# Graph attention with packed adjacency words: smaller units of tiles, independent steps, and a last tile weighed in three portions

### Which function is being tuned?

```python
# x: 8192x256 f32, adj: 8192x8192 int32 (symmetric, with the diagonal; a pair is drawn with chance 0.000244)
h = jnp.maximum(_layernorm(x, axis=-1), 0.0) @ W1 + b1
e = jax.nn.leaky_relu((h @ a1)[:, None] + (h @ a2)[None, :] + b2, 0.2)
attention = jnp.where(adj > 0, e, jnp.float32(-1000000000000.0))
attention = jax.nn.softmax(attention, axis=1)
out = x + jax.nn.elu(attention @ h)
```

### What was edited?

There are 19 units (8, eleven of 4, five of 2, two of 1) in place of 13 (five of 8, four of 4, four of 2). In units below 8 tiles a step's sums stay in one buffer, with the column parts side by side in partition rows, so each step stands alone; a unit of 1 tile picks 24 for its shortlist. Slots are turned one step earlier in TensorE's order, at the end of the step after the unit. The forecast of `tile_steps` has new constants. In the last step ScalarE takes the third signs before it normalises, and VectorE lists and places the last unit ahead of finishing, inverting and weighing earlier tiles. The last tile's rows land under three semaphores (4, 2 and 2 of its 8 transfers), and logits, exponents, weights and matmuls follow portion by portion. The checks are done ahead of the last tile, except that of its own density.

```diff
-UNIT_TILES = (8,) * 5 + (4,) * 4 + (2,) * 4
+UNIT_TILES = (8,) + (4,) * 11 + (2,) * 5 + (1,) * 2
...
-GATHER_STEPS = 0.8
+GATHER_STEPS = 0.85
+INDEX_LAG = 2.3
+ROWS_LAG = -0.6
+SUMS_LAG = 2.05
+PORTIONS = ((0, 4), (4, 6), (6, 8))
...
     def columns(self, j, part):
-        return (part * self.n + j) * PIECE
+        if self.n == OCTET:
+            return j * PIECE
+        return (j * self.split + part) * PIECE
 
     def chunk(self, j, c):
 
-        e = j % 2 * CHUNKS + c
-        part = e // self.n
-        return e % self.n, self.columns(j - j % 2, part), part
+        if self.n == OCTET:
+            return j % 2 * CHUNKS + c, self.columns(j - j % 2, 0), 0
+        return c % self.n, self.columns(j, 2 * (c // self.n)), 2 * (c // self.n)
...
 def tile_steps(units):
 
-    steps, free = [], 0.0
+    steps, summed, free = [], [], 0.0
     for u in units:
-        ready = u.final + 2.6
-        for _ in range(u.n):
-            free = max(free, ready) + GATHER_STEPS
-            steps.append(int(free + 0.2))
-            if u.final == STEPS - 1:
-                steps[-1] = max(STEPS, steps[-1])
-    for t in range(2, len(steps)):
-        steps[t] = max(steps[t], steps[t - 2] + 1)
+        for t in range(u.tile0, u.tile0 + u.n):
+            free = max(free, u.final + INDEX_LAG, summed[t - RING] if t >= RING else 0.0) + GATHER_STEPS
+            step = math.ceil(free + ROWS_LAG)
+            if t >= 2:
+                step = max(step, steps[t - 2] + 1)
+            if u.final == STEPS - 1 or step >= STEPS:
+                step = max(step, STEPS, steps[t - 1] + 1)
+            steps.append(step)
+            summed.append(step + SUMS_LAG)
     return steps
...
+    def shortlists_of(u):
+        return max(1, u.n // 2)
+
+    def short(u):
+        return SHORT if u.n > 1 else SHORT_ALONE
+
+    def shortlists_to(i):
+        return sum(shortlists_of(v) for v in units[:i + 1])
+
+    def portions(t):
+
+        if t < last_tile:
+            return [(t + 1, 0, PAIRS)]
+        return [(t + 1 + n, lo, hi) for n, (lo, hi) in enumerate(PORTIONS)]
...
+                    for n, lo, hi in portions(t):
+                        landed = rows_in[t % RING] if t < last_tile else last_rows_in[n - TILES]
+                        for q in range(lo, hi):
+                            pool.indirect_dma_start(
+                                out=gathered[:, t % RING, q, 0:ROW], out_offset=None, in_=table,
+                                in_offset=bass.IndirectOffsetOnAxis(ap=index[:, t * PAIRS + q:t * PAIRS + q + 1], axis=0),
+                                bounds_check=N - 1, oob_is_err=False).then_inc(landed, 16)
...
-            for k in range(last_step + 1):
+            def exponents_of(k):
+                for t in tiles(k):
+                    exponents(t, t + 1, 0, PAIRS)
+
+            def normalise_of(k):
+                for t in tiles(k):
+                    normalise(t)
+
+            def store_of(k):
+                for t in tiles(k):
+                    store(t)
+
+            for k in range(STEPS):
                 for c in range(CHUNKS):
-                    if k < STEPS:
-                        take_signs(k * CHUNKS + c)
+                    take_signs(k * CHUNKS + c)
                     if k < HEAD:
                         rectify_beside(k * CHUNKS + c)
                     if c == 0:
-                        for t in tiles(k - 1):
-                            exponents(t)
-                    if c == 1:
-                        for t in tiles(k - 2):
-                            normalise(t)
-                    if c == 2:
-                        for t in tiles(k - 3):
-                            store(t)
+                        exponents_of(k - 1)
+                    if c == (2 if k < STEPS - 1 else 3):
+                        normalise_of(k - 2)
+                    if c == 3:
+                        store_of(k - 3)
+            for k in range(STEPS, last_step + 1):
+                exponents_of(k - 1)
+                normalise_of(k - 2)
+                store_of(k - 3)
+            for n, lo, hi in portions(last_tile):
+                exponents(last_tile, n, lo, hi)
+                if lo == 0:
+                    normalise(last_tile - 1)
+            store_of(last_step - 2)
+            store_of(last_step - 1)
+            normalise(last_tile)
+            store(last_tile)
...
             def add_signs(k, c, u):
                 n = k * CHUNKS + c
                 at, _, part = u.chunk(k - u.first, c)
-                rows = slice(part * u.groups, (part + 1) * u.groups)
                 pe.wait_ge(signs_done, n + 1)
                 for h in range(2):
+                    to, ends = sums[k % 2], at == u.n - 1
+                    if u.n == OCTET:
+                        to, rows, lhs = sums[h], slice(0, P), scaled[:, at, :]
+                    elif u.n > 1:
+                        rows, lhs = slice((part + h) * u.groups, (part + h + 1) * u.groups), scaled[:, at, 0:u.groups]
+                    else:
+
+                        rows, lhs = slice(part * u.groups, (part + 2) * u.groups), scaled[:, h, 0:2 * u.groups]
+                        ends = h == 1
                     for s in range(PIECE // SUB):
                         cols = slice(s * SUB, (s + 1) * SUB)
-                        last = nc.tensor.matmul(sums[h][rows, cols], scaled[:, at, 0:u.groups],
-                                                signs[:, n % SIGN_RING, h, cols], start=False, stop=(at == u.n - 1))
+                        last = nc.tensor.matmul(to[rows, cols], lhs, signs[:, n % SIGN_RING, h, cols],
+                                                start=False, stop=ends)
                 last.then_inc(packs_done, 1)
...
             def merge(i):
 
                 u = units[i]
-                pe.wait_ge(shortlisted, (u.final + 1) // 2)
+                pe.wait_ge(shortlisted, shortlists_to(i))
                 if i > 0:
                     pe.wait_ge(index_ready, i)
-                wide = u.n // 2 * SHORT
+                wide = shortlists_of(u) * short(u)
                 for part in range(u.split):
                     last = nc.tensor.matmul(lists_ps[0:u.groups, part * wide:(part + 1) * wide],
                                             ident[:, part * u.groups:(part + 1) * u.groups],
-                                            shortlists[:, 0:u.n // 2, :].rearrange("p o c -> p (o c)"),
+                                            shortlists[:, :, :].rearrange("p o c -> p (o c)")[:, 0:wide],
...
             def weigh(t):
                 q = t % 2
-                pe.wait_ge(weights_ready, GROUP_COLS * (t + 1))
                 if t >= 2:
                     pe.wait_ge(acts_done, t - 1)
-                for i in range(PAIRS):
-                    last = nc.tensor.matmul(out_ps[q], weights[:, q, i, :], gathered[:, t % RING, i, :],
-                                            start=(i == 0), stop=(i == PAIRS - 1))
+                for n, lo, hi in portions(t):
+                    pe.wait_ge(weights_ready, GROUP_COLS * n)
+                    for i in range(lo, hi):
+                        last = nc.tensor.matmul(out_ps[q], weights[:, q, i, :], gathered[:, t % RING, i, :],
+                                                start=(i == 0), stop=(i == PAIRS - 1))
                 last.then_inc(pv_done, 1)
...
+            for k in range(STEPS):
+                u = unit_of_step[k]
+                if u.n < OCTET:
+                    number_columns(k, u)
+                elif k % 2 == 0:
                     for h in range(2):
-                        number_columns(k + h, unit_of_step[k])
+                        number_columns(k + h, u)
                 for c in range(CHUNKS):
-                    if k < STEPS:
-                        add_signs(k, c, unit_of_step[k])
+                    add_signs(k, c, u)
                     if k < HEAD:
                         project(k * CHUNKS + c)
                         if k * CHUNKS + c + 2 < BATCHES:
@@ -665,18 +726,21 @@
                         nc.tensor.transpose(s1_turned, s_cols[:, :, 1], ident[:, :]).then_inc(s1_turned_ready, 1)
                     if k == HEAD and c == CHUNKS - 1:
                         spread_s1(0)
-                    if c == 0 and k - 2 in number and number[k - 2] < len(units) - 1:
-                        turn_slots(number[k - 2])
                     if c == 0 and k - 1 in number and units[number[k - 1]].split > 1:
                         merge(number[k - 1])
                     if c == 1:
                         for t in tiles(k - 1):
                             weigh(t)
-                if k == STEPS:
-                    turn_slots(len(units) - 1)
+                if k - 1 in number:
+                    turn_slots(number[k - 1])
                 for t in tiles(k + 1):
                     if t % OCTET == 0 and t > 0:
                         spread_s1(t // OCTET)
+            merge(len(units) - 1)
```

(166 more changed lines are left out.)

10 lines of the change are left out of this document (4 added, 6 removed).

### Where does the old version spend its time?

One profiled execution on the slowest core, in us unless ns is written; L12 is line 12 of the kernel. 1 busy time (PEld: TensorE's weight loads), 2 busy tenths in 40 slices (PEclk: granted clock), 3 DMA queues, 4 the chain that ended last, 5 costly groups with the idle time before them and its releaser, 6 DMA issues.

```text
span 913.4 us, 10244 instructions
## 1 busy us (share of the span) xinstructions
PE 669.5 (73%) x2613; PEld 396.4 (43%) x2654; DVE 512.2 (56%) x2272; ACT 595.3 (65%) x498; POOL 557.4 (61%) x570
## 2 busy tenths in 40 slices
PE   1887886576877686768777678578787688777674
PEld 1665563143543453435434444345354345334363
DVE  8888666433465147434653356355746266766652
ACT  2666667765768687677676687667676586666311
POOL 3222211677647772777377754777777777777772
PEclk9999998786987888888979889779899788889777
DMA  8999999999999999999999999999999999999331
GB/s 306 381 386 399 399 373 405 406 399 385 387 398 401 401 402 406 402 400 403 408 397 400 402 379 416 402 399 353 408 400 401 402 357 402 401 402 371 101 76 48
DMA packets 77579, 337.12 MB, mean 369 GB/s; under 512 B 16438, under 2 KB 30842, under 8 KB 44752
## 3 DMA queue, kind: packets, MB, share of 16 engines
q1 hardware_dynamic: 39296, 270.68, 74.3%
q0 software_dynamic: 29008, 57.39, 17.8%
q10 hardware_dynamic: 9216, 8.39, 2.7%
HBM read 344.85 MB, written 16.81 MB: 396 GB/s over the span
## 4 chain that ended last, share of the span: by engine, by line
PE 26%; POOL 20%; DVE 20%; issue 17%; DMA 12%; ACT 2%; POOLq 1%; SPq 0%; ACTq 0%; DVEq 0%
POOL gathered L474 20%; PE ps L643 13%; PE ps L603 9%; DVE winners L781 6%; DMA gathered<-table,index 6%; DMA x_sb<-x 4%; PE ps L581 3%; DMA adj_sb<-adj 3%; DVE remaining L791 2%; ACT signs L491 2%; DVE stats L692 1%; DVE shortlists L788 1%; DVE slots L788 1%; DVE gathered L720 1%; DVE exp_out L880 1%
## 5 line engine op out<-in xcount | busy, mean ns | idle before, releaser
L474 POOL DMA_INDIRECT gathered<-table,index x512 | 516.9, 1010 | 222.2 <-issue 165.8
L491 ACT ACTIVATE signs<-adj_sb,below 128x2048 bf16<-128x2048 int32 x256 | 505.5, 1998 | 94.6 <-DMA adj_sb<-adj 94.2
L603 PE MATMUL ps<-signs,scaled 128*128 128x512 bf16 (+2 forms) x996 | 282.7, 428 | 81.0 <-ACT signs L491 78.9
L643 PE MATMUL ps<-gathered,weights 128*128 128x258 f32 x1024 | 269.7, 423 | 14.2 <-DVE weights L863 14.2
L643 PEld LDWEIGHTS ps<-gathered,weights 128*128 128x128 f32 x1024 | 218.5, 216 | 72.0 <-DVE weights L863 19.4
L603 PEld LDWEIGHTS ps<-signs,scaled 128*128 128x128 bf16 (+2 forms) x1024 | 101.8, 109 | 229.1 <-ACT signs L491 108.6
L781 DVE MAX8 winners<-ps 128x8 f32<-128x128 f32 x512 | 104.4, 279 | 91.5 <-PE ps L603 91.2
L592 PE MATMUL ps<-column,column_lhs 128*128 128x512 bf16 x115 | 46.5, 488 | 93.2 <-DVE winners L781 86.5
L844 DVE TENSOR_TENSOR logits<-s_spread,gathered 128x64 f32<-128x64 f32 x64 | 14.4, 225 | 177.9 <-DMA gathered<-table,index 177.7
L524 ACT ACTIVATE relu_out<-ps,recip 128x256 f32<-128x256 f32 x64 | 30.1, 470 | 96.8 <-DVE recip L873 96.6
L462 POOL DMA_DIRECT2D table<-gathered x32 | 22.8, 714 | 96.7 <-DVE s_cols L724 96.7
(11 more groups left out here) (97 smaller groups left out, 393.2 us busy)
## 6 DMA issues: line engine op xcount, KB each, us to landing
adj_sb<-adj SPq DMA_DIRECT2D x256, 1024.0 KB, 13.3
table<-gathered POOLq DMA_DIRECT2D x32, 257.0 KB, 11.8
gathered<-table,index POOLq DMA_INDIRECT x512, 6.1
out<-result ACTq DMA_DIRECT2D x64, 128.0 KB, 7.7
x_sb<-x POOLq DMA_DIRECT2D x13, 512.0 KB, 14.3
x_sb<-x SPq DMA_DIRECT2D x3, 512.0 KB, 7.7
w_ext<-L_gnn_W SPq DMA_DIRECT2D x1, 256.0 KB, 3.8
bound<-L_gnn_a SPq DMA_DIRECT2D x2, 128.0 KB, 6.3
```

What stands on the lines that cost most here:

```text
L474: pool.indirect_dma_start(out=gathered[:, t % RING, q, 0:ROW], out_offset=None, in_=table, in_offset=bass.IndirectOffsetOnAxis(ap=index[:, ...
L491: nc.scalar.activation(signs[:, n % SIGN_RING, :, :], adj_sb[:, n % ADJ_RING, :, :], ACT.Sign, bias=below[:, :]).then_inc(signs_done, 1)
L603: last = nc.tensor.matmul(sums[h][rows, cols], scaled[:, at, 0:u.groups], signs[:, n % SIGN_RING, h, cols], start=False, stop=(at == u.n - 1))
L643: last = nc.tensor.matmul(out_ps[q], weights[:, q, i, :], gathered[:, t % RING, i, :], start=(i == 0), stop=(i == PAIRS - 1))
```

### How fast was the old version?

| what | value |
|---|---|
| time of 3 runs, median (lowest to highest) | 911.91 us (910.59 to 914.14) |
| the profiled execution's own time | 915.23 us |
| its span | 913.4 us |
| busy: TensorE matmul, ScalarE, GpSimd, VectorE | 669.5, 595.3, 557.4, 512.2 us |
| traffic by DMA | 337.12 MB |
| loads of `adj` | 256 of 1024.0 KB |
| gathers | 512, on GpSimd's queue |
| mean granted TensorE clock | 0.87 of full speed |

### Did it help?

About level: a run takes 0.49% more time than it did.

The changed kernel took 918.24 us, the median of 6 runs (916.1 to 921.84), against 913.53 us for the kernel before beside it; the ratio is 1.0049, with a 95% interval of 1.0025 to 1.0073. The forecast was 897 us.

A forecast was written before the change was run, and what follows sets the result against it. The adjacency stream was taken to bound the kernel until about 850 us, then the chain from the last unit's index through gathers and matmuls. 11.5 + 4.3 + 1 - 2, about 15 us less, gave 897 us, between 888 and 908.

The forecast's parts named there:

- The gathers end 11.5 us sooner, near 884.5 us: At the end, on GpSimd: tile 63's gathers end near 884.5 us, where before they ended at 896.0.
- The index of tiles 60 and 61 at about 842 us: Near the stream's end: this index comes one step and a third after the tiles' loads, at about 842 us.
- The big term: GpSimd's last gathers: fed earlier, they end 11.5 us sooner, the largest part of the 15 us.
- Tile 63's index, put at 868 us: Last unit, of one tile: its index is ready by about 868 us, its gathers end near 884.5.
- A last unit of one tile gives a shorter end: Last unit cut to one tile: part of the change meant to end the gathers 11.5 us sooner.
- Portions save 4.3 us: Last tile's matmuls: only 4 of 16 wait for the last rows, so some 4.3 of 6.15 us go.
- Checks ahead of the end save about 1 us: After the last sums: checks done ahead of the end save about 1 us more.
- The stream ends 2 us later: Adjacency stream: it carries about one tile's gathers more before it ends, 2 us at 400 GB/s.
- The other side that I named: Rival, in the stream: six more small units stall it by more than the end gains, about 918 us; slower: 0.04.

The follow-up runs named there:

- the weights first: The changed kernel with the weights of tiles 58 and 59 made ahead of the last unit's list, tile 58 weighed before the last slots' turning: 910.92 us, ratio 0.9948.

### Why was the prediction wrong?

**The main cause.** The change moved the last unit's list and index ahead of the finishing, inverting and weighing of earlier tiles on VectorE. Tile 58's weights were so made at 875.7 us, 14 us after its exponents (861.8), its sums ended near 882, and GpSimd, whose ring holds 4 tiles, could not gather tile 62 before: it stood still for 10.23 us with the index ready since 864.7. The same move alone, in the otherwise unchanged kernel before, brought a wait of 7.9 us and 0.79% more time (0.47 to 1.1%), beside 0.49% (0.25 to 0.73%) for the whole change. Taken back in the changed kernel, it turned the 0.49% into a gain of 0.52% (0.17 to 0.87%), with the wait down to 2.4 us. In both runs TensorE's order moved along with VectorE's: the turn of the last slots, which in the change TensorE reaches early and waits 6.6 us for, stands ahead of tile 58's matmuls. Which of the two orders alone would hold tile 58 back was not run. The Trainium skill, "DVE: scalar operands, raw-bit mode, write accounting and state across instructions", section 5, calls VectorE's queue one in-order queue. The trace agrees, since weights whose inputs were ready at 862.6 us were made only after the last index (874.7).

**Step by step.**

- *The gathers end 11.5 us sooner, near 884.5 us.* This step failed. They ended at 904.9. I let tile 62's gathers follow tile 61's, and looked for the index and for GpSimd's own pace only. The third condition, a free place in the ring, is in the code that the diff leaves as it was (`pv_done`), and in the trace before it never held GpSimd beyond the usual 0.3 us between gathers (3.4 us in 11 pieces), so that I left it out. The diff even has it in the forecast of `tile_steps` (`summed[t - RING]`); my sum gave it nothing. The change moved the one thing it hung on: the list, that I had counted as a gain in latency, is a cost for whatever VectorE owes to a ring.
- *The index of tiles 60 and 61 at about 842 us.* It came at 851.0 (before: 848.7). I put the ends of the steps 12.8 us apart back from the end of the loads, 851 us; but the signs of the last step ended at 855.9 and those of tile 61's step at 830.4, where I had 825.4, and from there to the index it took another 20.6 us, where I had given 16.6. The order of the instructions holds it there: the list was done at 846.2 us, but TensorE turns a unit's slots behind all the additions of the next step (848.4 us), and VectorE places them behind that step's numbers (848.6 to 850.2 us). So even without the wait on the ring tile 62 would have begun at 872.7 us, 2.8 us before the old 875.5. The big term was at best a quarter of what I made it. Tile 63's index, put at 868 us, came at 874.7, but GpSimd needed it only later.
- *A last unit of one tile gives a shorter end.* It gave nothing here. From the index of tiles 60 and 61 on, GpSimd has 32 gathers of 1.3 us, 42 us, and works through; with one unit of 2 tiles at the end in its place (and the weights first) the kernel took 908.65 us (ratio 0.9918), no more than the 910.92 us (0.9948) with the two single tiles.
- *Portions save 4.3 us.* I had taken 12 of the 16 matmuls out of the 6.15 us (which would be 4.6). They saved 0.2 us between the last gather and the last sums (11.1 to 10.9 us), and with a single portion the changed kernel took the same time (0.58% above the kernel before, against 0.49%). The mechanism is sound and was blocked: VectorE reached the first portion at 906.8 us, when all rows had landed, since it first waited for tile 62's sums (904.8) and made eight checks. With the first portion taken ahead of these the same stretch took 7.4 us, against 11.5 us without; the size that I had given, about 4 us, is right for that order of this stretch, though the kernel's time (908.9 us against 910.92) is too noisy to show it.
- *Checks ahead of the end save about 1 us.* They saved 2.2: from the last sums to the end 5.1 us in place of 7.3.
- *The stream ends 2 us later.* The last signs began at 853.9 us against 853.3: 0.6 us, in two executions of which the later one was 3.6 us above its kernel's median and the earlier one 1.7 us above.
- *The other side that I named*, small units that stall the stream: true of the kernel before, where they alone cost 0.7% and moved the last signs' end from 855.3 to 866.4 us (in an execution 6 us above its median). In the change, whose steps below 8 tiles each use one buffer, the last signs ended at 855.9 us; that it is the single buffer that spares it was not run by itself. I had a real cost and the wrong kernel for it. That this rival's 918 us is also the measured median is luck: the way in which the time really rose I had not named.

Put together, the profiled spans differ by 8.9 us (gathers) less 0.2 (portions) less 2.2 (checks), which is 6.5 us, and the medians by 4.7 us. With most of the ring's wait gone, what is left of the gain is half a per cent, where I had forecast 1.6% (897 against 911.91 us). What bounds the end then is the index of tiles 60 and 61, 9 us later in the changed kernel's trace than I had put it, with 42 us of gathers behind it.

### What carries over to other kernels?

Where a gather or a load runs through a ring, it starts when index, engine and place are all there: for each tile at the end write down all three times, also the one whose wait is near zero today. Before work is moved ahead on an engine that works in order, list what it now stands in front of, and ask which of these frees a buffer; the short piece (1 us of weights here) goes first, the long one (12 us from the last numbers to the last index) after it. And splitting the last transfer into portions pays only if the engine that takes the portions isn't parked on something else when they land.

### What did the runs show of the hardware?

- TensorE's matmuls of the signs kept their length (428 and 427 ns in the mean) but their busy time fell from 282.7 to 183.2 us, and the edit places the two halves of a load in different partition rows of the sums, so that they can run at once. With the small units alone, where both halves went to the same rows, it was still 280.0 us. The two lines, first of the kernel before, then of the changed one:

```profile
L603 PE MATMUL ps<-signs,scaled 128*128 128x512 bf16 (+2 forms) x996 | 282.7, 428 | 81.0 <-ACT signs L491 78.9
```

```profile
L661 PE MATMUL ps<-signs,scaled 128*64 128x512 bf16 (+2 forms) x1016 | 183.2, 427 | 95.6 <-ACT signs L520 94.8
```

  The Trainium skill, "TensorE: Matmul & The Clock Gate", part 3 on packing small matmuls, says that tiles of the array with different positions overlap. The trace agrees, by these 99.5 us.
- The mean granted clock fell from 0.87 to 0.81, and the weighing matmuls took 499 ns in the mean in place of 423. It stayed at 0.87 to 0.88 when the kernel before was given only the small units or only the order, and at 0.81 to 0.82 in all variants of the changed kernel, the three that beat the kernel before included. So it comes with the rest of the change, in which TensorE's busy time fell from 669.5 to 635.2 us; which edit brings it was not run alone. It isn't free. Here tile 56 is weighed, in the last step but one, at a granted clock of 1.00 in the kernel before and 0.66 in the changed one:

```profile
842.02 3.75 PE L643 MATMUL ps<-gathered,weights 128*128 128x258 f32 x16
```

```profile
841.90 5.59 PE L702 MATMUL ps<-gathered,weights 128*128 128x258 f32 x16
```

  The additions, the turn and the index of tiles 60 and 61 come behind it, so part of that index's lateness may be these 1.8 us. In the changed kernel the wait for the ring hides them; what they cost without it was not run.
- A gap of 1.7 to 1.9 us follows behind the first gather of tile 62, in the changed kernel and in all six other variants; in the kernel before, where GpSimd came to tile 62 without a wait, there is none. The waits ahead of that gather differ widely, from 0.51 us (0.2 more than the usual gap) to 10.27 us, and behind the wait of 5.82 us ahead of tile 60 in the changed kernel no gap follows. So a wait alone doesn't make it; its cause stays open.
